# Reordering the input loads of a gated cross-attention block over two DMA queues

## What was changed

SyncE's wait is dropped. Mask, rows and Wo go over to ScalarE's queue, behind the weights; the column vectors move ahead of Wq on that queue. On SyncE's queue group 1, Wv, groups 2 and 3 and x follow Wk directly. No arithmetic and no other wait is changed.

```diff
@@ block.sync
             for n in range(2):
                 pairs = slice(NC // 2 * n, NC // 2 * (n + 1))
                 sp.dma_start(w_qk[:, 1, pairs, :], wkT[n]).then_inc(wqk_in[n], 16)
-            sp.wait_ge(wqk_in[0], 32)
-            sp.dma_start(mask_u8[:, :, :].rearrange("p b f -> p (b f)"),
-                         mask.partition_broadcast(P)).then_inc(mask_in, 16)
-            sp.dma_start(row[:, :, :], rows).then_inc(rows_in, 16)
             sp.dma_start(raw[:, GB:2 * GB, :], kv_in[1]).then_inc(raw_in[1], 16)
-            for i, w in enumerate((wvT, wo)):
-                sp.dma_start(w_vo[:, i, :, :], w).then_inc(wvo_in, 16)
+            sp.dma_start(w_vo[:, 0, :, :], wvT).then_inc(wvo_in, 16)
             sp.dma_start(raw[:, 2 * GB:NB, :].rearrange("p (g b) d -> p g b d", b=GB),
                          kv_in[2:NG].rearrange("g p b d -> p g b d")).then_inc(raw_in[2], 16)
             sp.dma_start(x1[:, :, :], x_in).then_inc(x_in_done, 16)
@@ block.scalar
             act.dma_start(raw[DH:P, 0:GB, :], kv_in[0, DH:P, :, :]).then_inc(raw_in[0], 16)
+            act.dma_start(col[:, :], cols).then_inc(cols_in, 16)
             for n in range(2):
                 pairs = slice(NC // 2 * n, NC // 2 * (n + 1))
                 act.dma_start(w_qk[:, 0, pairs, :], wqT[n]).then_inc(wqk_in[n], 16)
-            act.dma_start(col[:, :], cols).then_inc(cols_in, 16)
+            act.dma_start(mask_u8[:, :, :].rearrange("p b f -> p (b f)"),
+                          mask.partition_broadcast(P)).then_inc(mask_in, 16)
+            act.dma_start(row[:, :, :], rows).then_inc(rows_in, 16)
+            act.dma_start(w_vo[:, 1, :, :], wo).then_inc(wvo_in, 16)
```

## The program it belongs to

```python
def xattn(features, masks, latents, ...):     # per batch row: 64 keys of context, 64 latents, D = 128
    x, lat = _layernorm(features, gm, bm), _layernorm(latents, gl, bl)
    kv_input = concatenate([x, lat], axis=1)
    q, k, v = lat @ Wq, kv_input @ Wk, kv_input @ Wv          # 16 heads of 64
    sim = einsum('bhqd,bhfd->bhqf', q * SCALE, k)
    alphas = softmax(where(kv_mask, sim - max(sim), -inf), axis=-1)
    return einsum('bhqf,bhfd->bhqd', alphas, v).reshape(b, q_len, INNER) @ Wo

x = x + tanh(g_xattn[0]) * xattn(ctx_1024, mask, _layernorm(x), ...)
x = x + tanh(g_ffn[0]) * ffn(_layernorm(x), U1, V1, b1, U2, V2, b2)   # low rank, gelu
```

## Baseline

| what | value |
| --- | --- |
| time, median of 3 runs (lowest, highest) | 151.31 us (150.49, 152.22) |
| the profiled execution: its own time, span of its slowest core | 150.83 us, 149.0 us |
| spans of cores 0 to 7 | 147.9, 148.4, 148.2, 149.0, 148.4, 147.9, 147.8, 148.3 us |
| TensorE busy, its share of the chain that ended last (core 3) | 95%, 87% |
| DMA share of that chain, all of it a wait for Wq | 6% |
| from issue to landing, halves of Wk (SyncE's queue), of Wq (ScalarE's) | 4.3, 6.7 us |
| from issue to landing, mask, group 1, Wv, Wo | 4.8, 5.2, 6.3, 7.4 us |
| issue of the mask, that is the end of SyncE's wait, core 3 and core 0 | 6.43, 8.07 us |
| issue of the column vectors on ScalarE's queue, core 3 | at 2.56 us, lasting 0.45 us |
| first use of rows, mask, Wv with Wo (core 3) | 15.08, 21.96, 23.11 us |

### Its profile

One profiled execution on the slowest core, in us unless ns is written; L12 is line 12 of the kernel. 1 busy time (PEld: TensorE's weight loads), 2 busy tenths in 40 slices (PEclk: granted clock), 3 DMA queues, 4 the chain that ended last, 5 costly groups with the idle time before them and its releaser, 6 DMA issues.

```text
span 149.0 us, 3164 instructions; the slowest of 8 cores (147.8 to 149.0 us)
## 1 busy us (share of the span) xinstructions
PE 141.1 (95%) x1082; PEld 126.2 (85%) x1082; DVE 108.1 (73%) x279; ACT 116.5 (78%) x402; POOL 68.3 (46%) x76
## 2 busy tenths in 40 slices
PE   6958999999999999999999999999999999999971
PEld 2444999998998899999999999999999999998641
DVE  1551879897899898579887689887796974365642
ACT  1126349999999999989999899897969679566850
POOL 1200724970565379725473406960693954131100
PEclk9999999999999999999999999999999999999998
DMA  4989910000000000000000000000000000000112
GB/s 119 221 128 383 296 34 2 2 4 0 0 0 0 4 0 0 2 4 2 0 0 4 0 0 2 7 0 0 0 0 4 0 0 2 0 4 0 35 35 70
DMA packets 3295, 5.09 MB, mean 34 GB/s; under 512 B 624, under 2 KB 1776, under 8 KB 3280
## 3 DMA queue, kind: packets, MB, share of 16 engines
q1 hardware_dynamic: 2768, 4.24, 10.1%
q10 hardware_dynamic: 512, 0.66, 1.9%
HBM read 4.38 MB, written 0.52 MB: 33 GB/s over the span
## 4 chain that ended last, share of the span: by engine, by line
PE 87%; DMA 6%; ACT 2%; DVE 2%; ACTq 1%; issue 1%; DVEq 0%
PE bank L371 19%; PE bank L312 15%; PE bank L313 14%; PE bank L314 14%; PE bank L411 10%; DMA w_qk<-wqT 6%; PE bank L449 5%; PE bank L319 3%; PE bank L334 1%; PE bank L492 1%; PE bank L519 1%; ACT w_qk L837 1%; PE bank L505 1%; PE bank L541 1%; DVE a_lo L1154 1%
## 5 line engine op out<-in xcount | busy, mean ns | idle before, releaser
L1413 POOL TENSOR_TENSOR probs<-probs,rsum 128x512 f32<-128x512 f32 x32 | 33.1, 1040 | 41.4 <-DVE rsum L1082 41.4
L780 ACT ACTIVATE probs<-bank,neg_max 128x128 f32<-128x128 f32 x128 | 46.2, 407 | 1.2 <-DVE neg_max L1075 1.1
L371 PE MATMUL bank<-kvT,tT 128*128 128x128 f32 x256 | 34.0, 275 | 0.0
L371 PEld LDWEIGHTS bank<-kvT,tT 128*128 128x128 f32 x256 | 31.9, 191 | 0.9
L780 ACT ACTIVATION_READ_ACCUMULATOR probs<-bank,neg_max 128x1 f32 x128 | 31.3, 247 | 0.0
L1087 DVE TENSOR_TENSOR pt_lo<-bank,pt_hi 128x512 fp32r<-128x512 f32 x32 | 21.4, 682 | 6.7 <-ACT pt_hi L787 6.5
L1075 DVE TENSOR_REDUCE neg_max<-bank 128x4 f32<-128x512 f32 x32 | 21.9, 686 | 0.6
L761 ACT ACTIVATE tT<-bank 128x512 f32<-128x512 f32 x29 | 18.4, 634 | 4.8 <-PE bank L314 4.3
L787 ACT ACTIVATE pt_hi<-bank 128x512 fp32r<-128x512 f32 x32 | 19.6, 630 | 1.5 <-PE bank L411 1.2
L1070 DVE TENSOR_TENSOR bank<-bank,mask_add 128x256 f32<-128x256 f32 x32 | 13.7, 427 | 9.4 <-PE bank L371 9.3
L312 PE MATMUL bank<-latT_hi,a_hi 128*128 128x256 f32 x64 | 19.8, 309 | 0.6 <-DVE latT_lo L1045 0.6
(11 more groups left out here) (101 smaller groups left out, 275.6 us busy)
## 6 DMA issues: line engine op xcount, KB each, us to landing
w_qk<-wkT SPq DMA_DIRECT2D x2, 256.0 KB, 4.3
w_qk<-wqT ACTq DMA_DIRECT2D x2, 256.0 KB, 6.7
w_vo<-wvT SPq DMA_DIRECT2D x1, 512.0 KB, 6.3
w_vo<-wo SPq DMA_DIRECT2D x1, 512.0 KB, 7.4
raw<-kv_in SPq DMA_DIRECT2D x1, 512.0 KB, 8.7
x<-x_in SPq DMA_DIRECT2D x1, 512.0 KB, 9.7
out<-raw SPq DMA_DIRECT2D x3, 128.0 KB, 1.8
raw<-kv_in SPq DMA_DIRECT2D x1, 256.0 KB, 5.2
```

The costliest lines, as they stand in the source:

```text
L371: mm = pe.matmul(sc_bank[h][:, n * P:(n + 1) * P], tT[:, g % 2, k, 2 * c:2 * c + 2, :].rearrange("p h q -> p (h q)"), kvT[:, g % 2, k, :], ...
L780: mm = act.activation(probs[:, e, c, :], sc_bank[h][:, n * P:(n + 1) * P], ACT.Exp, bias=neg_max[:, e, c:c + 1], accum_out=sums[:, e, c:c ...
L1413: pool.tensor_tensor(v, v, rsum[:, s % 2, HB * h:HB * (h + 1)].unsqueeze(2).to_broadcast([P, HB, KV]), ALU.mult).then_inc(probs_done, 1)
```

## A guess before measuring

TensorE, busy almost without a gap, was taken to make the end follow the first t product's start. For the slowest core -1.05 +1.0 us gave about nothing: 151.3 us, range 150.1 to 152.9 us.

## On the chip

Run time went up by 2.5%.

| what | before | after |
| --- | --- | --- |
| time, median (lowest) | 151.22 us (150.49) | 155.33 us (154.53) |
| ratio after to before, 95% interval | | 1.025 [1.0163, 1.0336] |
| the profiled execution: its own time, span of its slowest core | 150.83, 149.0 us | 154.53, 152.6 us (core 1) |
| from issue to landing, halves of Wk, of Wq | 4.3, 6.7 us | 4.8, 8.6 us |
| from issue to landing, group 1, Wv, Wo | 5.2, 6.3, 7.4 us | 8.0, 10.4, 13.5 us |

The kernel is 2.5% slower.

The account below looks back on a forecast made before the run.

Parts of the forecast that it names:

- the end moves with the start of the first t product: TensorE is busy almost without a gap from the folded weights on; t began at 14.94 us on core 3, 13.89 on core 0.
- the mask, put behind Wq on the same queue, no longer runs beside it: Core 3's mask transfer ran beside the last quarter of Wq; removing this collision gains up to 1.57 us, 1.05 against core 0.
- the last of Wq lands 0.5 to 1 us later: Wq shares engines with group 1 and Wv, landing at 9.0 to 10 us; TensorE wants it at 9.6: 0 to 0.5 lost.
- that of the column vectors: On ScalarE's queue, column vectors ahead of Wq slide its issues by 0.45 us; core 0's first half has some 0.5 to spare.
- rows and mask are wanted only from 15 and 21 us: Mask, rows and Wo land later but are wanted only from 15, 21 and 23 us; no loss was put in the sum.
- The way to the other side: Eight cores pulling Wv and group 1 delay Wq past 11 us; every core loses 1.6 us, 153.0 us; slower by over 1%: 0.23.
- the 1.57 us idle stretch of one core: On core 3 before the change, TensorE idled 1.57 us before the second half of the folds, which came late.
- the spare time of the other seven: On cores like 0, folds ran gapless behind the dummies, whose end at 8.57 us set the start; the change removes nothing there.

## Looking back

### Why the prediction was wrong

The kernel is slower by 2.5% (155.33 against 151.22 us), where 151.3 us was forecast. The main cause is that SyncE's wait for the first halves of the weights is gone: nothing holds back SyncE's loads, and the second half of Wq, on ScalarE's queue, comes too late for TensorE. With the single wait put back into the changed kernel it took 151.63 us; with the wait alone taken out of the old kernel it took 152.98 us. When Wq's last piece had landed, 1124 to 1606 KB had passed SyncE's queue in the changed kernel, against 640 KB on seven of eight cores before.

But group 1 and Wv beside Wq are not enough. With the column vectors moved back behind Wq, where they also stand between Wq and the mask, and still no wait, Wq's last piece landed at 9.09 us on average over the cores, against 8.93 us before and 10.98 us in the changed kernel. So what the change did on ScalarE's queue is needed as well: the column vectors ahead of Wq, the mask right behind it. How much each of the two adds while SyncE does not wait, no run separates.

- That the end moves with the start of the first t product: right. On core 1 that start moved from 14.35 to 18.55 us and the span from 148.4 to 152.6 us, both by 4.2 us.
- That the mask, put behind Wq on the same queue, no longer runs beside it, worth up to 1.57 us on the slowest core and 1.05 us in the sum: this step failed, and the gain did not come. On that core (3) the second folds started at 10.52 us before and at 11.40 us after. The mask was not out of the way: 96 of its 128 pieces had begun there before Wq's last piece landed, and 23 to 118 on the eight cores. With SyncE waiting and the column vectors ahead, having mask, rows and Wo behind Wq made its last piece 1.0 us later on average (9.75 against 8.75 us), though SyncE sent nothing behind Wk until then.
- That the last of Wq lands 0.5 to 1 us later, at 9 to 10 us, and costs 0 to 0.5 us on many cores and 1.0 us in the sum for the slowest: this is the other step that failed, by its size. Its last piece landed at 10.1 to 11.9 us and its folds started at 11.2 to 12.5 us, on core 1 2.57 us later than before. One term that was mis-sized is that of the column vectors, 5 KB put ahead of Wq and costed at 0.45 us of issue. Without the wait, the 192nd of the queue's 320 pieces of 2 KB (64 of raw group 0, 256 of Wq) landed at 7.59 us on average with them ahead and at 6.65 us with them behind: 0.94 us. With them ahead and SyncE waiting, nothing was lost (150.64 us).
- The clock was left out of the sum. Where TensorE stood idle twice, 0.72 and 1.85 us on core 1, the granted clock fell from 1.00 to 0.50, and the stretch from the second folds to t took 1.63 us longer. Seven dummy matmuls in the gap kept the clock at 1.00; Wq was as late, and the time was 153.69 us, a gain on the whole that is not clear of noise.
- That rows and mask are wanted only from 15 and 21 us, so that they may land later: wrong for rows. GpSimd waited for them until 17.2 to 17.6 us on three cores. It works in order and held the operation for group 1 behind them, and the spans of these cores grew 0.7 to 0.95 us beyond the move of t. They were not the slowest cores, so late Wq hides this: with that operation moved ahead alone the changed kernel took 155.88 us. It shows once Wq is in time: 156.29 us with the column vectors moved back alone, 151.28 us with both edits. So the change laid two traps in a row, and curing the first alone did not make the kernel faster.
- The way to the other side that was named, Wq landing after 11 us because others take half of the engines, is near to what happened (after 11 us on three cores, 10.1 to 10.9 us on five). It was priced at 1.6 us on every core and 153.0 us. The slowest core lost 2.57 us by lateness and 1.63 us by the clock.

Neither the 1.57 us idle stretch of one core nor the spare time of the other seven said what would fill a queue that was held back.

### What to carry to other kernels

A wait between loads that looks like lost time may be the only thing that gives one queue's critical transfer the engines: before it is dropped, ask which load, on the other queue, will be outrun. Put the loads that are wanted first at the head of both queues with nothing small before them, and hold back all that has time. Queueing behind them was not enough here: the mask, right behind Wq, was under way before Wq had landed. When an edit of the order moves a loss elsewhere, test the cures together: here moving GpSimd's operation alone gave 155.9 us, moving the column vectors alone 156.3 us, and both 151.3 us.

### What the runs showed of the hardware

In these traces two full queues share the DMA engines by transfers, not by bytes. This is counted from the transfer records of core 0's trace, per microsecond from the first packet of the loads, which is 2.2 to 2.3 us behind the start of the span (4-byte signals are among the records):

```
us     SyncE: records, KB   ScalarE: records, KB
the kernel before
5-6     47   74             197  216   (SyncE's queue runs dry behind its wait)
the kernel after
1-2    108  210              31   14   (18 of the 31 are column vectors of 40 bytes)
2-3     68  110             112    9   (100 of the 112 are column vectors)
5-6     66  136              67  120
6-7     68  168              60  105
7-8     45  176              50   75   (SyncE 4 KB pieces of Wv, ScalarE 2 KB of Wq, 1 KB of mask)
8-9     45  148              42   43
9-10    26   64              25   25   (ScalarE: mask alone)
10-11   25   50              29   29
```

In the kernel after, from 5 us on, while both queues are full, they move nearly the same number of records per microsecond, whatever their sizes. A queue whose pieces are 1 KB gets 0.3 to 0.6 of the bytes of one whose pieces are 2 or 4 KB (from 8 to 11 us). If this held for the column vectors too, the 128 pieces of 40 bytes would use up 128 turns, in which SyncE's queue can send 128 pieces of 2 KB, or 256 KB; at the 300 GB/s that core 1 moved from 10 to 12 us that is an estimated 0.9 us, in which ScalarE's queue moves 5 KB. The 0.94 us measured between the two kernels without the wait is near to it. While SyncE waits this lead does no harm to the time (150.64 us), and in the kernel before, SyncE's queue runs dry and ScalarE's gets the engines to itself (197 records in one microsecond). Without the wait the lead is not given back: Wq's last piece, too, is late. The Trainium skill, "DMA: Bandwidth & Descriptors", section "Queues, rings and completion order", says that each DMA engine goes round its queues packet by packet; the nearly equal counts agree with equal turns, and how many pieces make a turn they do not show. Its section "Issuing engines are not separate DMA queues" says that a second issuing engine saves only issue time, as all share the same engines; here, too, moving mask, rows and Wo to ScalarE's queue gained nothing (151.63 against 150.43 us of the kernel before, with SyncE's wait in place and the column vectors ahead).

Being behind on the same queue is not being later. With SyncE's wait put back, the mask stands directly behind Wq, and 69 to 120 of its 128 pieces began before Wq's last piece had landed; until then SyncE's queue had sent nothing behind Wk. Wq's last piece came at 9.1 to 10.5 us, against 8.4 to 9.3 us where mask, rows and Wo stayed on SyncE's queue. With the column vectors between the two only 0 to 18 pieces began that early. This is the likely source of the 0.6% that the wait does not give back; no run took the mask away alone.

The mask is a broadcast: its 128 pieces of 1 KB all read the same 1 KB. While it passes, a core can move little: 75 GB/s at 8 to 10 us on core 3 before, and in the kernel after on core 0 only 51 records in a whole microsecond (9-10), both queues together, against 133 at 5-6. SyncE's queue is as slow as ScalarE's there (26 and 25 records). It is not so on every core: on core 3 after, whose mask passed from 7.8 to 12.0 us, the window from 10 to 12 us has 288 GB/s. That all pieces read one place in memory may be the reason; no run tried it.
